# Layer 0's edge phase: the last softmax stretches cut to 6, 5 and 3 groups, two groups weighed to a step there, weighing put ahead of older outputs

**Profile.** One profiled execution on the slowest core, in us unless ns is written; L12 is line 12 of the kernel. 1 busy time (PEld: TensorE's weight loads), 2 busy tenths in 40 slices (PEclk: granted clock), 3 DMA queues, 4 the chain that ended last, 5 costly groups with the idle time before them and its releaser, 6 DMA issues. The chain is left out here.

```text
span 3611.5 us, 58116 instructions
## 1 busy us (share of the span) xinstructions
PE 2674.0 (74%) x15606; PEld 2311.8 (64%) x15606; DVE 2735.6 (76%) x7459; ACT 1120.2 (31%) x2425; POOL 2591.9 (72%) x2565
## 2 busy tenths in 40 slices
PE   5877760565663999999999967777777777777774
PEld 3444440333332999999999957766776767776663
DVE  7999971677775999999999758676767666666664
ACT  3444430111112666666666501111111111111111
POOL 3777776777753777777777367777777777777775
PEclk9888875555555999999999989888888888888886
DMA  4444442454544888888888643333333333333330
GB/s 122 113 108 111 113 95 43 103 111 106 114 95 137 244 260 251 255 258 256 253 256 253 182 127 109 98 97 97 96 97 99 99 99 97 98 98 97 96 96 31
DMA packets 467670, 493.83 MB, mean 137 GB/s; under 512 B 91392, under 2 KB 348705, under 8 KB 467378
## 3 DMA queue, kind: packets, MB, share of 16 engines
q0 software_dynamic: 87808, 173.73, 20.4%
q1 hardware_dynamic: 210354, 212.90, 19.6%
q10 hardware_dynamic: 169344, 105.19, 9.5%
HBM read 290.41 MB, written 210.64 MB: 139 GB/s over the span
## 5 line engine op out<-in xcount | busy, mean ns | idle before, releaser
L1359 PE MATMUL e_psK<-WE,e_kTm 128*128 128x128 f32 x6272 | 861.6, 308 | 0.4 <-DVE e_prod L1168 0.4
L1359 PEld LDWEIGHTS e_psK<-WE,e_kTm 128*128 128x128 f32 x6272 | 854.7, 224 | 3.7 <-issue 0.8
L955 POOL DMA_INDIRECT n_t<-scratch_T,n_idx x392 | 570.4, 1455 | 229.9 <-issue 166.9
L1162 DVE SCALAR_TENSOR_TENSOR e_kTm<-e_et,e_psT 128x512 f32<-128x512 int32 x784 | 476.8, 679 | 112.2 <-PE e_psT L1349 111.7
L1021 PE MATMUL n_psQ<-WN_hi,n_hi 128*128 128x384 f32 x1568 | 537.9, 343 | 30.0 <-DVE n_lo L944 28.8
L1021 PE MATMUL n_psQ<-WN_lo,n_hi 128*128 128x384 f32 x1568 | 527.8, 337 | 0.0
L1021 PE MATMUL n_psQ<-WN_hi,n_lo 128*128 128x384 f32 x1568 | 527.8, 337 | 0.0
L1133 POOL DMA_INDIRECT e_kv<-scratch_KV,scol x392 | 376.8, 961 | 163.7 <-issue 119.1
L372 POOL DMA_INDIRECT ecol<-scratch_AD,dcol x392 | 380.7, 971 | 150.1 <-issue 114.8
L1142 POOL DMA_INDIRECT out<-e_mean,sidx x392 | 390.4, 996 | 134.4 <-issue 109.0
L541 POOL DMA_INDIRECT e_srow<-scratch_HA,scol x392 | 372.0, 949 | 135.3 <-issue 121.3
(11 more groups left out here) (227 smaller groups left out, 4765.4 us busy)
## 6 DMA issues: line engine op xcount, KB each, us to landing
n_x<-in_x SPq DMA_DIRECT2D x196, 256.0 KB
scratch_KV<-n_qkv ACTq DMA_DIRECT2D x98, 512.0 KB
scratch_HA<-n_rows ACTq DMA_DIRECT2D x98, 264.0 KB
scratch_T<-e_out SPq DMA_DIRECT2D x98, 264.0 KB
n_ha<-scratch_HA SPq DMA_DIRECT2D x98, 264.0 KB
n_nt<-in_nt_flat SPq DMA_DIRECT2D x98, 256.0 KB
out<-n_x SPq DMA_DIRECT2D x98, 256.0 KB
scratch_QX<-n_x SPq DMA_DIRECT2D x98, 256.0 KB
```

The lines of the kernel that those rows point to most:

```text
L955: pool.indirect_dma_start(t0[b.slot(4)][:, g, :], None, d["T0"][:, :], bass.IndirectOffsetOnAxis(ap=idx[b.slot(4)][:, g:g + 1], axis=0)).t ...
L1162: dve.scalar_tensor_tensor(out=kTm[n % 2][:, t, :], in0=et[n % 2][:, :], scalar=float(t), in1=psT[n % 2][:, :], op0=ALU.is_equal, op1=ALU. ...
L1359: mm = pe.matmul(psK[:, g, :], kTm[n % 2][:, t, g * P:(g + 1) * P], keep["WE"][:, t, :], start=(t == 0), stop=(t == ETYPES - 1))
```

**Starting point.**

| what | value |
|---|---|
| time, median of 3 runs | 3612.21 us (3611.45 to 3612.68) |
| the profiled execution's own time | 3613.36 us |
| its span in the trace | 3611.5 us |
| VectorE busy, whole span | 2735.6 us (76%) |
| TensorE busy, whole span | 2674.0 us (74%) |
| GpSimd busy, whole span | 2591.9 us (72%) |
| granted TensorE clock from 600 to 1100 us | 0.50 |
| layer 0's gathers: first and last start | 568.1 us, 1063.9 us |

**Task.**

```python
h = (x @ W).reshape(N, H, D)                       # H = 4 heads, D = 32
e = leaky_relu(a_src[src] + a_dst[dst], 0.2)
e_max = segment_max(e, dst)
ex = exp(e - e_max[dst])
denom = segment_sum(ex, dst)
alpha = ex / (denom[dst] + 1e-16)
out = segment_sum(h[src] * alpha[:, :, None], dst)
```

**Modification.** The list of stretches becomes twelve of seven groups, then 6, 5 and 3 (15 stretches), and the seven parts of each stretch's softmax are spread over the steps in which the next stretch is gathered: two or three parts fall into one step behind the shorter ones, and all seven of the last stretch into one. The step of each group's weighing is now worked out ahead: it comes one step behind the fourth part of its stretch at the earliest, one group to a step up to group 69 and up to two from group 70. On VectorE a step now weighs first, then divides the groups weighed two steps ago, then adds up those weighed one step ago. The loops of the other engines follow the same lists. The steps go from 113 to 103.

```diff
-    LAG = 12
+    PARTS = 7
+    SIZES = [SG] * 12 + [6, 5, 3]
+    NK = len(SIZES)
+    ends_at = [sum(SIZES[:k + 1]) - 1 for k in range(NK)]
+    of_group = [k for k, size in enumerate(SIZES) for _ in range(size)]
+    part_at = [[ends_at[k] + 1 + i * (SIZES[k + 1] if k + 1 < NK else 1) // PARTS for i in range(PARTS)] for k in range(NK)]
+    weigh_at = []
+    for n in range(NB):
+        ready = part_at[of_group[n]][4] + 1
+        crowd = 2 if n >= 10 * SG else 1
+        step_full = n >= crowd and weigh_at[n - crowd] == weigh_at[n - 1]
+        weigh_at.append(max(ready, weigh_at[n - 1] + (1 if step_full else 0)) if n else ready)
+    for k in range(2, NK):
+        assert weigh_at[ends_at[k - 2]] + 1 <= part_at[k][4]
...
+            k = of_group[n]
+            return k, NT - (n + 1) * G, SB - (n - ends_at[k] + SIZES[k]) * G
+
+        def tiles_of(k):
+
+            return NT - (ends_at[k] + 1) * G, SIZES[k] * G, SB - SIZES[k] * G
+
+        def parts(s):
+
+            return [(k, i) for k in range(NK) for i in range(PARTS) if part_at[k][i] == s]
+
+        def weighed(s):
+            return [n for n in range(NB) if weigh_at[n] == s]
+
+        def before(k, sizes):
+
+            return sum(sizes[k % 2:k:2])
+
+        user, last_user = [], {}
+        for n in range(NB):
+            at = (of_group[n] % 2, place(n)[2])
+            user.append(last_user.get(at))
+            last_user[at] = n
+        STEPS = range(weigh_at[-1] + 3)
...
-                    a = NS - 1 - k
+                    t0, tiles, r = tiles_of(k)
                     if k >= 2:
                         sp.wait_ge(mask_done, 3 * (k - 1))
                     for h in range(H):
-                        sp.dma_start(drow[k % 2][h * S1:h * S1 + SB, :],
-                                     d["dst_rows"][a * SB:(a + 1) * SB, :]).then_inc(drow_ld[k % 2], 16)
+                        sp.dma_start(drow[k % 2][h * S1 + r:h * S1 + SB, :],
+                                     d["dst_rows"][t0:t0 + tiles, :]).then_inc(drow_ld[k % 2], 16)
                     if k >= 3:
-                        sp.wait_ge(goes_t, SG * (k - 2))
-                    sp.dma_start(goes[k % 3][:, :], d["goes_on"][a * SB:(a + 1) * SB, :].rearrange(
+                        sp.wait_ge(goes_t, ends_at[k - 3] + 1)
+                    sp.dma_start(goes[k % 3][:, r * P:], d["goes_on"][t0:t0 + tiles, :].rearrange(
                         "(o t) e -> o (t e)", o=1)).then_inc(goes_ld[k % 3], 16)
...
-                    if (s + 3) % SG == 0 and 0 < (s + 3) // SG < NS:
-                        load((s + 3) // SG)
-                    n = s - LAG - 2
-                    if 0 <= n < NB:
-                        k, a, t = place(n)
+                    for k in range(1, NK):
+                        if ends_at[k - 1] - 2 == s:
+                            load(k)
+                    for n in weighed(s - 2):
+                        k, t0, t = place(n)
                         sp.wait_ge(out_done, n + 1)
                         sp.wait_ge(tail_done, 2 * (k + 1))
-                        sp.dma_start(d["T0"][(a * SB + t) * P:(a * SB + t + G) * P, :].rearrange("(g p) f -> p g f", g=G),
+                        sp.dma_start(d["T0"][t0 * P:(t0 + G) * P, :].rearrange("(g p) f -> p g f", g=G),
                                      out[k % 2][:, t:t + G, :]).then_inc(stored[k % 2], 16)
...
-                    if k >= 2:
-                        pool.wait_ge(msg_done, n - 2 * SG + 1)
+                    k, t0, t = place(n)
+                    if user[n] is not None:
+                        pool.wait_ge(msg_done, user[n] + 1)
                     for g in reversed(range(G)):
-                        at = a * SB + t + g
+                        at = t0 + g
                         pool.indirect_dma_start(srow[k % 2][:, t + g, :], None, d["HA"][:, :], bass.IndirectOffsetOnAxis(
...
-                    if 0 <= s - LAG - 2 < NB:
-                        divide(s - LAG - 2)
-                    if 0 <= s - LAG < NB:
-                        weigh(s - LAG)
-                    if 0 <= s - LAG - 1 < NB:
-                        add_up(s - LAG - 1)
-                    k, i = stage(s)
-                    if i == 0:
-                        scores(k)
...
-                    if (s + 1) % SG == 0 and (s + 1) // SG <= NS:
-                        masks((s + 1) // SG - 1)
+                    for n in weighed(s):
+                        weigh(n)
+                    for n in weighed(s - 2):
+                        divide(n)
+                    for n in weighed(s - 1):
+                        add_up(n)
+                    for k, i in parts(s):
+                        if i == 0:
+                            scores(k)
...
+                    if s in ends_at:
+                        masks(ends_at.index(s))
...
-                        pe.wait_ge(msg_done, SG * (k - 1))
-                        pe.wait_ge(edge_done, SG * (k - 1))
+                        pe.wait_ge(msg_done, ends_at[k - 2] + 1)
+                        pe.wait_ge(edge_done, ends_at[k - 2] + 1)
...
+                    for k, i in parts(s):
+                        if i == 0:
+                            turn_rows(k)
...
+                    for n in weighed(s):
+                        turn_messages(n)
+                    for n in weighed(s - 1):
+                        turn_back(n)
...
-                    act.wait_ge(gathered[k % 2], 16 * SB * (k // 2 + 1))
-                    act.activation(score[:, 0, :, 0:SB], srow[k % 2][:, :, P:HA].rearrange("e t h -> e h t"),
+                    act.wait_ge(gathered[k % 2], 16 * G * before(k + 2, SIZES))
+                    act.activation(score[:, 0, :, r:SB], srow[k % 2][:, r:SB, P:HA].rearrange("e t h -> e h t"),
...
+                    for k, i in parts(s):
+                        if i == 0:
+                            pick(k)
...
+                    for n in weighed(s):
+                        chained(n)
```

More of the change, by code:

```diff
@@ L457, in edges_0 @@
         out, msg, total = two("out", [P, SB, HA]), two("msg", [P, G, P]), two("total", [P, ROWS])
-        ends, apart, away = sb("ends", [1, NT + 1], I32), sb("apart", [1, NT]), sb("away", [1, NS, H, S1])
+        ends, apart, away = sb("ends", [1, NT + 1], I32), sb("apart", [1, NT]), sb("away", [1, NK, H, S1])
         same, decay, cont = sb("same", [L, P]), sb("decay", [L, P]), sb("cont", [L, 1])
@@ L520, in _ @@
                 for s in STEPS:
-                    if (s + 3) % SG == 0 and 0 < (s + 3) // SG < NS:
-                        load((s + 3) // SG)
-                    n = s - LAG - 2
-                    if 0 <= n < NB:
-                        k, a, t = place(n)
+                    for k in range(1, NK):
[3 more added lines that the diff above has]
+                        k, t0, t = place(n)
                         sp.wait_ge(out_done, n + 1)
                         sp.wait_ge(tail_done, 2 * (k + 1))
-                        sp.dma_start(d["T0"][(a * SB + t) * P:(a * SB + t + G) * P, :].rearrange("(g p) f -> p g f", g=G),
+                        sp.dma_start(d["T0"][t0 * P:(t0 + G) * P, :].rearrange("(g p) f -> p g f", g=G),
                                      out[k % 2][:, t:t + G, :]).then_inc(stored[k % 2], 16)
                 for i in range(2):
-                    sp.wait_ge(stored[i], 16 * SG * len(range(i, NS, 2)))
+                    sp.wait_ge(stored[i], 16 * sum(SIZES[i::2]))
             @block.gpsimd
@@ L573, in max_over_tiles @@
                 def max_over_tiles(k):
-                    a = NS - 1 - k
                     dve.wait_ge(ends_t, k + 1)
                     if k:
+                        low = tiles_of(k - 1)[2]
                         dve.tensor_copy(slots(AT_M)[:, :, SB:S1], max_row[(k - 1) % 2][:, 0:L].rearrange(
-                            "o (h s) -> o h s", s=S1)[:, :, 0:1]).then_inc(slot_set, 1)
+                            "o (h s) -> o h s", s=S1)[:, :, low:low + 1]).then_inc(slot_set, 1)
                     else:
@@ L582, in max_over_tiles @@
                     dve.tensor_tensor_scan(max_row[k % 2][:, 0:L][:, ::-1],
-                                           away[:, a, :, :].rearrange("o h s -> o (h s)")[:, ::-1],
+                                           away[:, k, :, :].rearrange("o h s -> o (h s)")[:, ::-1],
                                            psS[0:1, AT_M:AT_M + H * S1][:, ::-1], -BIG, op0=ALU.add,
@@ L613, in den_over_tiles @@
                     if k:
+                        low = tiles_of(k - 1)[2]
                         dve.tensor_copy(slots(AT_S)[:, :, SB:S1], den_row[(k - 1) % 2][:, 0:L].rearrange(
-                            "o (h s) -> o h s", s=S1)[:, :, 0:1]).then_inc(den_slot_set, 1)
+                            "o (h s) -> o h s", s=S1)[:, :, low:low + 1]).then_inc(den_slot_set, 1)
                     else:
@@ L669, in divide @@
                     if k >= 2:
-                        dve.wait_ge(stored[k % 2], 16 * SG * (k // 2))
```

(71 more changed lines are left out.)

**Estimate beforehand.** Gathers pace layer 0's edge phase, but the tail behind the last gather sets its end. About 4 us late plus some 18 us bare softmax, after weighing first's saving, gave +19 us net: 3631 us, 8 in 10 between 3604 and 3642.

**After the run.** Run time stayed within half a per cent, up by 0.47%.

The changed kernel takes 3630.63 us, median of 5 runs (3628.80 to 3631.08), beside 3612.21 us for the kernel before (5 runs, 3611.45 to 3614.66): 18.4 us slower by the medians. The ratio over all these runs is 1.0047, 95% interval [1.0035, 1.0058].

| stretch of the span, us | before | after | difference |
|---|---|---|---|
| up to the first gather of layer 0's edges | 568.1 | 566.2 | -1.9 |
| first gather to the start of the last division | 551.2 | 568.9 | +17.7 |
| from there to the end | 2492.2 | 2494.3 | +2.1 |
| span | 3611.5 | 3629.4 | +17.9 |

The account below looks back on a forecast made before the run.

Parts of the forecast that it names:

- The tail sets the end, and nothing behind the barrier changes: Layer 0's edge phase: only what follows the last gather, 52 us before the change, sets its end; the next phase stays unchanged.
- Two groups to a step are no cheaper than two steps: Layer 0's edge steps: psB is one buffer, second turning back waits for the first division; about 8.1 us a pair.
- The groups do not keep up with the gathers: Groups 74 to 91 take 73 us at 4.07 us, beside 71 us of gathers; about twelve groups remain as the tail begins.
- The tail holds bare softmax: Tail of layer 0's edge phase: some 18 us of unhidden softmax, 12 of the last stretch, 6 of the one before.
- The sum: Whole change: tail about 4 us late, some 18 us bare softmax, less weighing first's 0.6 us in single steps; about +19 us net.
- The strongest case against it: Steps keep up with the gathers, tail is 3 + 13 + 24 us, giving 3601 us; chance of faster 0.21.

**Why the prediction was right.**

The main cause of the 18.4 us: the steps that hold two groups and several parts of the softmax took longer than the gathers beside them, so the last softmax began 29.4 us behind the start of the last gather (1095.9 against 1066.5 us), where 4.0 us had passed before (1067.9 against 1063.9 us), and VectorE then did that whole softmax with no group's work to hide it. Measured part by part: weighing ahead of dividing, alone, made the kernel faster by about 5 us (3607.6 us beside 3612.9); on top of it, the short stretches and the two groups to a step together cost 13.9 us (3621.5 us with both, and the last softmax still over seven steps), and pressing the whole last softmax into one step cost another 9.2 us (3630.6 us). -5, +14 and +9 give the 18 us. By the traces' length of the phase the same parts are -5.1, +15.4 and +7.4 us.

**The tail sets the end, and nothing behind the barrier changes: right.** The tail is what comes behind the last gathers: the last softmax and the groups still to be added up, ahead of a barrier. The phase of layer 0's edges grew by 17.7 us from its first gather to its last division, and the rest of the span differs by 0.2 us net.

**Two groups to a step are no cheaper than two steps: right, and a little worse than said.** The prediction put a pair at 8.1 us, from two divisions, two scans, two turnings back and a set of messages in one loop, since the one buffer psB makes the second turning back wait for the first division. The trace shows 8.47 us, with 1.27 us of idle VectorE between the two divisions, beside 8.14 us for two single steps of the kernel before and 6.56 us for two with weighing first. Turning the second group of each pair back into another PSUM bank took that wait to 0.16 us, the pair to 7.36 us, and the whole kernel from 3630.6 to 3621.3 us. So the wait for this one buffer accounts for 9 to 12 us of what the pairs cost (9.4 us by the medians, 10.4 us by the length of the phase, 11.9 us beside the runs of the kernel before taken with each). The Trainium skill, Perfetto Trace Analysis, section Matmuls, says that independent matmul groups should rotate through PSUM banks so that the next group's matmuls overlap the reading out of one; the trace agrees, with the 1.27 and 0.16 us above.

The prediction did not name another share of it: a group can be weighed only behind the fifth of the seven parts of its stretch's softmax, so pairs run out of groups. With stretches of seven and two groups to a step, nine of the 25 steps from the first pair to the last weighing weigh nothing, and that kernel took 3614.2 us, 6.6 us more than with weighing first alone. No run separates this from the price of the pair itself.

**The groups do not keep up with the gathers: right.** The prediction's bound was 73 us for eighteen groups at 4.07 us against 71 us of gathering, before any softmax. The first softmax instructions of the last four stretches came 35.7, 35.7 and 27.7 us apart, where the gathers of 6, 5 and 3 groups need 30.4, 25.3 and 15.2 us. They add up to 28 us more than the gathers need.

**The tail holds bare softmax: right, and more of it than said.** The prediction put 12 us of it on the last stretch and 6 us on the one before. VectorE's timeline of the changed kernel, from the first to the last instruction of the last stretch's softmax and the first weighing behind it:

```profile
1095.93 0.27 DVE L588 COPY e_dst_part<-e_psR 116x128 f32<-116x128 f32 x1
...
1098.14 0.15 DVE L606 COPY e_psS<-e_max_row 1x4 f32<-1x4 f32 x1 [0.44 <-PE e_psS L756]
...
1101.34 0.15 DVE L632 COPY e_decay<-e_ex 116x1 f32<-116x1 f32 x1 [0.48 <-ACT e_ex L839]
...
1105.80 0.29 DVE L666 TENSOR_TENSOR e_share<-e_ex,e_inverse 116x128 f32<-116x128 f32 x1
1107.76 0.69 DVE L674 TENSOR_TENSOR e_msg<-e_srow,e_psW 128x512 f32<-128x512 f32 x1 [1.67 <-PE e_psT L789]
```

For 10.2 us (1095.93 to 1106.09) VectorE does nothing for any group, and another 1.67 us go by until TensorE, whose part of the softmax comes first in its step, has turned the messages of an earlier group. Together that is about the 12 us. The softmax of the stretch before cost more than its 6 us: from its first instruction to that of the last one pass 27.7 us (1068.20 to 1095.93), in which two pairs of groups go through; at 8.47 us a pair, some 11 us are left, an estimate. Spreading the last softmax over seven steps gave back 7.4 us of the phase, not all of it: with two groups to a step three of those seven steps weigh no group, and one of them holds no group at all.

**The sum came out closer than its terms, in part by luck.** The prediction let the tail begin 4 us late, with twelve groups still to add up at 4.07 us as before, added 18 us of bare softmax and took off what weighing first saves, 0.6 us a single step, to reach 19 us; 4 and 18 give 22, and how many steps make up the other 3 us it does not say. In the trace the softmax of the last stretch but one starts 2.2 us later than the last one of the kernel before, counted from each kernel's first gather (1068.20 against 1067.89 us of the span), and ten groups are added up behind it, all in pairs: there is no single step in which weighing first could save anything. The time from there to the last division's end is 67.6 us against 52.1 us. Five pairs at 8.47 us make 42.4 us of it, where twelve groups at 4.07 us were 48.8; the two bare softmax stretches make some 22.6 us instead of 18, and some 2.6 us go by as the last steps empty. Misses in both directions met, and the phase grew by 17.7 us where 19 had been forecast.

**The strongest case against it did not come about.** It had the steps keep up with the gathers, which leaves six groups and the bare softmax behind the last gather, and 3601 us. Six groups were indeed all that was left to add up when the last softmax started (two of them already weighed), but the steps were some 28 us behind the gathers by then. Short stretches with one group to a step keep the steps single, and then it is the gathers that wait: a buffer's place is wanted again before its group has been weighed, GpSimd stood idle for 8.9 and 2.6 us for that reason, its last gather started 11 us later, and the kernel took 3617.6 us. Weighing first alone was the only version below the kernel before.

What stays open: the cost of the short stretches and that of the pairs are not independent. Alone they cost 10.0 and 6.6 us on top of weighing first, together 13.9 us, and the runs do not say how the overlap divides.

**What to carry to other kernels.**

Before work is packed into fewer steps of a pipeline over several engines, take the length of one step's loop from the trace and see whether a packed step is shorter per item; here two items in one step took 8.47 us, beside 6.56 us in two single steps, and 1.11 us of the difference went when the second item got a buffer of its own. See, too, whether enough items are ready to fill the packed steps. Cutting the last blocks smaller shortens the tail only if the steps in front of it keep pace with the loads, so compare the steps' distance with the loads' before counting what is left behind the last load. An instruction that fits into a wait of its engine is worth trying by itself: moving the weighing ahead of the division took 0.79 us off each step of the tail.
